# Two masked attentions: future keys zeroed in the probabilities on GpSimd instead of masked in the turned scores

## The diff under test

In the attentions with a mask, the mask matmul ahead of the turned scores is left out, and the first matmul of each bank starts the accumulation. The untransposed scores keep their mask, so the row maximum is the same. After the exponential of each bank GpSimd goes over it in place with `affine_select`, which keeps an element where an affine function of its position is not negative and writes 0 elsewhere: key <= query. In the second self-attention a second selection over the same bank keeps key > query - 64; it waits for the first. Ahead of each selection stands an add of one column (`arrived`), which comes after the wait. The weighted values wait for the selections of all four banks in place of the exponentials.

```diff
--- before.py
+++ after.py
@@ -32,6 +32,7 @@
 ROUND = 1.5 * 2.0 ** 23
 TWO_PI = 2.0 * np.pi
 NEG = -1e30
+WINDOW = 64
 
 
 def rows(c):
@@ -125,7 +126,7 @@
                        ALU.pow).then_inc(n.rstd_done, 1)
 
 
-def heads_attention(nc, name, x, k, w_in, w_out, qkv_bias=None, out_bias=None, mask=None,
+def heads_attention(nc, name, x, k, w_in, w_out, qkv_bias=None, out_bias=None, mask=None, window=None,
                     rope=None, batch_rope=None, ctx_t=None, scale=1.0, loads=(),
                     x_arrives={}, pool_after=None):
 
@@ -195,6 +196,10 @@
              "pv_done", "o_wide_done", "o_rows_done", "share_done", "o_n_done", "o_tp_done",
              "o_t_done", "out_p_done", "x_biased", "x_done"))
 
+        if mask is not None:
+            arrived = sb("arrived", [P, 2 * HG])
+            selected, causal_done = sem("selected"), sem("causal_done")
+
         blocks = ctx.enter_context(ExitStack())
         block = blocks.enter_context(nc.Block())
 
@@ -307,17 +312,13 @@
             def scores_turned(b, par):
                 for g in range(HG):
                     pe.wait_ge(max_done, 4 * b + g + 1)
-                    if mask is not None:
-                        pe.matmul(score_banks[g][:], mask[:],
-                                  k.ident_bf[:, None, :].broadcast_to([P, 4, S]), start=True, stop=True,
-                                  skip_group_check=True)
                 for j in range(4):
                     for g in range(HG):
                         c, _, half = head_rows(group_heads(g)[j])
                         strip = slice(32 * g, 32 * g + 32)
                         pe.matmul(score_banks[g][:, j * S:(j + 1) * S],
                                   k_t[strip, par, half, c, :], q_t[strip, par, c, :],
-                                  start=mask is None and j == 0, stop=True, skip_group_check=True)
+                                  start=j == 0, stop=True, skip_group_check=True)
 
             def turn_max(b):
                 pe.wait_ge(parts_done, b + 1)
@@ -338,7 +339,7 @@
                             last.then_inc(shifted, 1)
 
             def weighted_values(b, vbuf):
-                pe.wait_ge(exp_done, 4 * b + 4)
+                pe.wait_ge(exp_done if mask is None else selected, 4 * b + 4)
                 pe.wait_ge(v_done, b + 1)
                 waits(pe, x_done, b)
                 for h in range(H):
@@ -590,6 +591,23 @@
                                                   sin[:, :, f, :][:, :, None, :].broadcast_to(
                                                       [P, 2, H, HD // 2]), ALU.mult)
                     last.then_inc(sin_done, 1)
+                if live(SC) and mask is not None:
+                    b = t - SC
+                    for g in range(HG):
+                        pool.wait_ge(exp_done, 4 * b + g + 1)
+                        pool.tensor_tensor(arrived[:, g:g + 1], k.eps[:, 0:1], k.eps[:, 0:1], ALU.add)
+                        kept = pool.affine_select(probs_t[:, g, :, :], probs_t[:, g, :, :],
+                                                  [[0, 4], [1, S]], ALU.is_ge, 0.0, base=0,
+                                                  channel_multiplier=-1)
+                        if window is not None:
+                            kept.then_inc(causal_done, 1)
+                            pool.wait_ge(causal_done, 4 * b + g + 1)
+                            pool.tensor_tensor(arrived[:, HG + g:HG + g + 1], k.eps[:, 0:1], k.eps[:, 0:1],
+                                               ALU.add)
+                            kept = pool.affine_select(probs_t[:, g, :, :], probs_t[:, g, :, :],
+                                                      [[0, 4], [-1, S]], ALU.is_ge, 0.0,
+                                                      base=window - 1, channel_multiplier=1)
+                        kept.then_inc(selected, 1)
                 if live(1) and out_bias is not None:
                     b = t - 1
                     pool.wait_ge(xn_done, b + 1)
@@ -1703,7 +1721,7 @@
                               rows_of["L0_xattn_bv"], a["ctx_t"], [loaded["L0_xattn_w_in"]])
             experts(nc, "l0f", x, k, w["L0_router"], rows_of["L0_router_b"], (experts_high, experts_low),
                     expert_bias, [loaded["L0_router"], (experts_split, 2 * KC)])
-            heads_attention(nc, "l1a", x, k, w["L1_attn_w_in"], w["L1_attn_w_out"], mask=window,
+            heads_attention(nc, "l1a", x, k, w["L1_attn_w_in"], w["L1_attn_w_out"], mask=window, window=WINDOW,
                             scale=HD ** -0.5,
                             loads=[loaded["L1_attn_w_in"], loaded["L1_attn_w_out"]])
             heads_attention(nc, "l1x", x, k, w["L1_xattn_w_in"], w["L1_xattn_w_out"],
@@ -1729,7 +1747,7 @@
     q, key = np.arange(S)[:, None], np.arange(S)[None, :]
     odd = (np.arange(P) // HD % 2).astype(np.float32)[:, None]
     return {"tables": np.concatenate([
-        np.eye(P), np.where(key > q, NEG, 0.0), np.where((key > q) | (key <= q - 64), NEG, 0.0),
+        np.eye(P), np.where(key > q, NEG, 0.0), np.where((key > q) | (key <= q - WINDOW), NEG, 0.0),
         1 - odd, odd, np.broadcast_to(np.arange(E), (P, E)), rope,
         np.broadcast_to(freq, (P, half)),
         np.isin(np.arange(P)[:, None] % (2 * HD) - np.arange(4), (0, 4))], 1).astype(np.float32)}
```

## What the kernel has to compute

```python
# layer 0: causal
dots = jnp.einsum('bnih,bnjh->bnij', q, k)          # q, k after rope
mask = i[:, None] < i[None, :]
dots = jnp.where(mask, jnp.float32(-100000.0), dots)
attn = jax.nn.softmax(dots, axis=-1)
o = jnp.einsum('bnij,bnjh->bnih', attn, v)

# layer 1: causal with a window of 64 keys
allowed = (j <= i) & (j > i - WINDOW)
scores = scores + jnp.where(allowed, 0.0, -jnp.inf)
weights = jax.nn.softmax(scores, axis=-1)
out = jnp.einsum('bhst,bhtd->bhsd', weights, v)
```

## Where the time went without the edit

| | before |
|---|---|
| time, median of 3 runs | 1713.88 us (1711.63 to 1714.83) |
| the profiled execution: its time, its span | 1714.25 us, 1711.5 us |
| TensorE busy over the span | 1464.5 us (86%) |
| VectorE, ScalarE, GpSimd busy | 1127.2, 674.2, 534.1 us |
| one normal pass of the second masked attention | 10.8 us, 32 sequences |
| small GpSimd add of one column (L122, l1a) | 0.191 us, 32 times |
| exponential of one bank (L509) | 0.61 us, 128 times in each attention |

### Profiler output for the unedited kernel

How to read it: one execution, slowest core, us unless ns; L and a number is a source line. 1 busy time by engine, 2 the same in 40 slices (tenths; PEclk the granted TensorE clock), 3 DMA queues, 4 the chain that set the end, 5 groups by cost and what they waited for, 6 DMA issues and landing times. The chain is left out here.

```text
span 1711.5 us, 45661 instructions
## 1 busy us (share of the span) xinstructions
PE 1464.5 (86%) x16654; PEld 1100.0 (64%) x16654; DVE 1127.2 (66%) x2829; ACT 674.2 (39%) x1590; POOL 534.1 (31%) x652
## 2 busy tenths in 40 slices
PE   2899999997998999997999999985999999822866
PEld 1677777765996777775777777754777777611323
DVE  4777777763776888885444444434776777757987
ACT  0344444432332111111444444432555555533844
POOL 2333323350111111110000000006888888714007
PEclk9999999998999999998999999997999999975987
DMA  7000000000110000000000000000000000010002
GB/s 261 2 2 0 0 0 0 0 2 16 34 31 19 1 0 0 0 0 1 2 1 0 0 0 0 2 2 16 15 12 12 15 12 13 8 51 0 1 7 92
DMA packets 31919, 26.98 MB, mean 16 GB/s; under 512 B 3033, under 2 KB 30177, under 8 KB 31585
## 3 DMA queue, kind: packets, MB, share of 16 engines
q1 hardware_dynamic: 30528, 25.64, 4.6%
q10 hardware_dynamic: 1312, 0.29, 0.1%
HBM read 21.73 MB, written 4.19 MB: 15 GB/s over the span
## 5 line engine op out<-in xcount | busy, mean ns | idle before, releaser
L605 POOL TENSOR_TENSOR l1x_rms<-l1x_sum_sq,minus_half 128x32 f32<-128x32 f32 x32 | 185.1, 5785 | 2.5
L928 DVE SCALAR_TENSOR_TENSOR x_all<-l0f_pair,l0f_weight,x_all 128x256 f32 (+1 forms) x256 | 123.2, 481 | 34.1 <-PE l0f_pair L894 27.0
L501 DVE TENSOR_TENSOR x_all<-l1a_o_bank,x_all 128x256 f32 (+1 forms) x32 | 13.6, 425 | 138.4 <-PE l1a_o_bank L368 138.4
L122 POOL TENSOR_TENSOR l1a_var_eps<-l1a_mean_var,eps 128x1 f32<-128x1 f32 x32 | 6.1, 191 | 315.1 <-DVE l1a_mean_var L116 315.1
L509 ACT ACTIVATE l1a_probs_t<-l1a_scores 128x512 f32<-128x512 f32 x128 | 73.7, 616 | 65.6 <-PE l1a_scores L334 65.6
L509 ACT ACTIVATE l0a_probs_t<-l0a_scores 128x512 f32<-128x512 f32 x128 | 73.7, 617 | 65.1 <-PE l0a_scores L334 65.1
L589 POOL TENSOR_TENSOR l0a_by_sin<-l0a_qk,tables 128x256 f32<-128x256 f32 x64 | 58.3, 930 | 128.0 <-DVE l0a_qk L441 128.0
L417 DVE TENSOR_REDUCE l0a_neg_max<-l0a_scores 128x4 f32<-128x512 f32 x128 | 79.4, 682 | 28.1 <-PE l0a_scores L303 28.1
L417 DVE TENSOR_REDUCE l1a_neg_max<-l1a_scores 128x4 f32<-128x512 f32 x128 | 79.4, 683 | 25.1 <-PE l1a_scores L303 24.8
L894 PE MATMUL l0f_pair<-experts_high,l0f_xn_high 128*128 128x512 f32 x256 | 89.7, 431 | 0.0
L417 DVE TENSOR_REDUCE l1x_neg_max<-l1x_scores 128x4 f32<-128x512 f32 x128 | 79.5, 683 | 8.6 <-PE l1x_scores L296 8.1
(11 more groups left out here) (330 smaller groups left out, 4008.8 us busy)
## 6 DMA issues: line engine op xcount, KB each, us to landing
l0x_c_t<-in_ctx_t SPq DMA_DIRECT2D x32, 128.0 KB, 2.1
l1x_c_t<-in_ctx_t SPq DMA_DIRECT2D x32, 128.0 KB, 2.1
out<-x_all SPq DMA_DIRECT2D x8, 512.0 KB, 2.9
x_all<-in_x SPq DMA_DIRECT2D x1, 3584.0 KB, 13.1
L_experts_sb<-in_L_experts SPq DMA_DIRECT2D x1, 2048.0 KB, 12.1
L_attn_w_in_sb<-in_L_attn_w_in SPq DMA_DIRECT2D x2, 768.0 KB, 9.3
L_xattn_w_in_sb<-in_L_xattn_w_in SPq DMA_DIRECT2D x2, 768.0 KB, 14.6
l1f_down_raw<-in_w_down SPq DMA_DIRECT2D x1, 704.0 KB, 6.8
```

Of the source, the lines that this page charges most:

```text
L122: pool.tensor_tensor(n.var_eps[:, par, :], n.mean_var[:, par, 1:2], k.eps[:, 0:1], ALU.add).then_inc(n.eps_added, 1)
L501: dve.tensor_tensor(seq(x, b), out_p, seq(x, b), ALU.add).then_inc(x_done, 1)
L605: pool.tensor_tensor(rms[:], sum_sq[:], k.minus_half[:, 0:2 * H], ALU.pow).then_inc(rms_done, 1)
L928: dve.scalar_tensor_tensor(seq(x, b), pair_banks[e // 2][:, e % 2 * D:(e % 2 + 1) * D], weight[:, par, e:e + 1], seq(x, b), ALU.mult, ALU. ...
```

## Forecast, written ahead of the run

The prediction took TensorE as the bound before, then a loop through GpSimd in the second attention: 14.6 us in place of 10.82, +3.8 us x 32 = +120 us, first attention 0. It predicted 1838 us, range 1750 to 1940.

## Measured

Change in run time: +5.2%.

| | before | after |
|---|---|---|
| time, median | 1714.36 us (1711.63 to 1717.49) | 1805.46 us (1804.13 to 1808.23) |
| span of the profiled execution | 1711.5 us | 1802.1 us |
| TensorE, GpSimd busy | 1464.5, 534.1 us | 1452.5, 835.5 us |
| pass of the first masked attention | 10.87 us | 10.77 us |
| pass of the second masked attention | 10.81 us | 13.7 to 14.0 us in 27 of 31, 12.3 us in 4 |

The kernel is slower by 91 us, a ratio of 1.0523 with a 95% interval of 1.0507 to 1.0538. A pass is measured from one start of the weighted values to the next, over all 32 sequences. In the first attention these starts run from 61.34 to 389.56 us, 328.2 us where it was 336.5. In the second they run from 815.34 to 1238.02 us, 422.7 us where it was 331.4. So the second attention accounts for +91.3 us, about as much as the whole kernel lost.

What follows compares the result with a forecast made beforehand.

Steps and rivals of the forecast that it cites:

- Its low case: Second attention: a selection at the cast's rate, 0.6 us, gives +30 us; one at 1.2 us gives +184 us.
- the mechanism forecast: Second attention: weighted values wait for eight GpSimd selections, closing a loop; +3.8 us x 32 = +120 us.
- a lower clock: TensorE idling for a quarter of each pass may be granted a lower clock, which only adds; no size given.
- idle for a quarter of a pass: TensorE's idle share of each pass after the change, given as a possible reason for a lower clock.
- The term that was mis-sized: One GpSimd selection over 512 columns: between 0.6 and 1.2 us, 0.95 taken as an estimate.
- 1.13 was reckoned: Second attention, one selection's step: eight selections 7.6 us, their eight small adds with hand-overs about 1.4 us.
- the forecast pass of 14.6 us: Second attention: 4.96 us to the first exponential, 0.60 for it, 7.6 selections, about 1.4 adds; 10.82 before.
- The 4.96 us from the weighted values to the first exponential: Second attention: 5.99 us from weighted values to first exponential before, 4.96 without the mask matmuls.
- The first attention: First masked attention: four selections with adds, about 4.8 us, fit behind the exponentials; saved 1.03 us mostly not collected; counted 0.
- the 10 us allowed: First attention: counted 0, within 10 us either way for disturbed VectorE and GpSimd work.
- The reason given: First attention: the next x's turn at 208.92 waits for VectorE's normalisation (208.16 + 0.71), which comes no sooner.
- The way to the other side: Selection of 0.3 us fits the slack; if first-attention VectorE follows, both passes lose 1.03 us, about 1648 us; faster 0.05.

## Review

### Why the prediction was right, and where its terms were off

The change was forecast to make the kernel slower by 124 us, to 1838 us; it became slower by 91 us, to 1805.46. (The forecast's terms add up to +120 us, or 1834; the last 4 us have no term. Its low case, a selection of 0.6 us and +30 us, is 1744 us and lies below the range given, which starts at 1750.)

**The main cause is a loop through GpSimd in the second masked attention.** The weighted values of a sequence wait for eight selections, two for each of four banks, and the exponentials that these work on come only 5.12 us after the previous weighted values. At the full clock the pass is 5.12 us, then 0.60 for the first exponential and about 0.1 to hand it over, then 6.43 for eight selections with their small adds: 12.3 us where TensorE alone would need 9.95. That was the mechanism forecast. With one selection per bank in place of two, which leaves the window out, the pass was 9.95 us and the kernel took 1683.04 us. With all eight selections made, but into a buffer that the weighted values neither read nor wait for, which leaves the mask out, it took 1684.36 us. So the wait costs the time, and GpSimd's work in itself costs none.

**Second cause, not in the sum: TensorE's clock.** The forecast named a lower clock as something that could only add, and gave it no price. In the pass read, after standing idle for 2.26 us, TensorE ran the weighted values at 1.2 instead of 2.4 GHz, 1.94 us in place of 1.08, and the following projection took 2.61 in place of 2.05. In 27 of 31 passes a stretch at the lower clock made 12.3 us into 13.7 to 14.0; in the other four the granted clock was 1.00, and they took 12.3 us. With the scores computed twice, which shortened the idle stretch to 1.39 us, the clock stayed high (0.99 over the attention against 0.88), and the kernel took 1762.47 us, 43 us less for more work. The forecast took TensorE to be idle for a quarter of a pass; by its own terms it was a third (4.8 of 14.6 us), and it measured 2.26 of about 13.8. The Trainium skill, "TensorE: Matmul & The Clock Gate", section "What's actually happening", says that a monitor sets TensorE's clock by how busy the engine has been recently, and that its lower level is half the full clock. The trace agrees on the level, 0.50, and on the place, at the idle stretch or up to 1 us behind it; why four passes kept the full clock no run here explains.

**The term that was mis-sized: the selection.** No row before had one, and 0.95 us was taken between the rates of a cast and of a subtraction. It measured 0.635 us, near the cast's rate. With its add and hand-over it took 0.80 where 1.13 was reckoned, 2.6 us a pass too much. The missing clock, about 1.5 us a pass, made up more than half of that, so the forecast pass of 14.6 us came near the usual 13.8 by two errors of opposite sign. That the total came so near is in part luck: at the full clock, with the scores computed twice, the loss was about 47 us. The 4.96 us from the weighted values to the first exponential was nearly right (5.12), because a mask matmul left out saves 0.87 us, not its 1.03 of busy time.

**The first attention came out as forecast.** Its four selections end 1.5 us before TensorE comes to the weighted values, and the saved matmul was hardly collected: the pass went from 10.87 to 10.77 us. With the selections in this attention alone the kernel took 1707.39 us, 8 us under the kernel before beside it and within the 10 us allowed. Only about 3 us of that are the normal passes (28 times 0.1 us). The rest was in no term. It came mostly from one of the last passes, 13.32 us before and 8.89 after: by the trace, GpSimd's splitting of the experts' weights had held up a cast of VectorE there for 2 us, and the selections pushed it behind that pass. The reason given, that the turn of the next x waits for VectorE's normalisation, held too. Moving that normalisation forward brought the pass to 10.00 us and the kernel to 1685.05 us, 22 us less (20 by the ratios to the kernel before); the same move in the kernel before was worth nothing that can be measured (1711.49 us against 1712.2, both with the mask matmul).

**The way to the other side** that the forecast named needed a selection of 0.3 us. The runs add a nearer one: where one selection per bank is enough, as in the first attention and in the run that left the window out, a step of 0.80 us fits, and that run was 1.8% faster than the kernel before. It does not compute the reference, as keys older than 64 positions keep their weight. The kernel with selections in the first attention alone and the earlier normalisation does, and it was 1.6% faster.

### What to carry to other kernels

Work moved to an idle engine costs nothing only if its whole latency fits between its producer and the next consumer: add up the loop (consumer to producer, plus every step of the new engine) and compare it with the pass of the busiest engine. Where the loop is longer and leaves TensorE idle in each pass, price the clock as well; here it was 43 of 91 us, and useless matmuls in the gap won that back. Where a removed matmul does not shorten the pass, look at what the next matmul waits for: moving that one VectorE instruction released the whole gain.

### What the hardware did that was not expected

An idle stretch of 2.26 us in a pass of 12 to 14 us was followed by a drop of the clock in most passes, and one of 1.39 us was not. The second also came with 0.90 us more matmuls in a pass; which of the two kept the clock high is not shown. Nor does the idle stretch decide alone: four of the 31 passes kept the full clock, and the last three of these, nine passes apart, came behind the same 2.26 us as the slow ones.

Small GpSimd and VectorE instructions lengthen each other. In the first attention the add of one column takes 0.19 us alone and 0.71 us beside VectorE's sum of two SBUF operands (206.72 in the timeline of the changed kernel). The normalisation takes 0.70 us while GpSimd works on the rotation and 0.41 us when it was moved ahead of that. VectorE's cast of the sixteen maxima takes 0.17 us alone. In the kernel before, beside a GpSimd subtraction of 2048 columns, it took 2.13 us once (379.02) and ended with the first of the two subtractions. In the second attention of the changed kernel it took 0.33 us on average, ending with GpSimd's last selection, but nobody waited for it there. The selections beside VectorE's maxima, which read PSUM, took 0.635 us, and the maxima 0.684, as before (0.683).

The Trainium skill, "GPSIMD Engine Reference", section "Key points", says that GpSimd shares its SBUF interfaces with VectorE, with contention beside VectorE instructions that are in a 2-port mode or have two SBUF inputs. The add beside the sum of two SBUF operands agrees, with 0.71 us; in which mode the normalisation and the cast ran no run here shows.
